# The last four tiles in two groups of two, and one stream of 16 expert jobs in a decoder layer on one core

## The chip, the core and the metric

One NeuronCore of a Trainium2 chip runs the kernel. The metric is device time in microseconds (us), as the median of the runs. The engines are TensorE (PE, matmuls and transposes), VectorE (DVE), ScalarE (ACT), GpSimd (POOL), and SyncE (SP), which issues plain transfers. Each works through its own list in order and waits on semaphores for the others. Everything here is in fp32 but a few small counting and broadcast matmuls.

## What is computed

A decoder layer on 16 sequences ("tiles") of 128 tokens with 128 features. Three blocks follow one another, each on a normed copy of `x` and added to it:

```
x = x + ln(ssm(xn) + moe_top1(ssm(xn)))     # scan over 16 states; 4 experts, one is chosen for each token
x = x + softmax(q(xn) @ k(ctx).T) @ v(ctx)  # per sequence, 128 queries and 128 keys
x = x + ln(xn + moe_top2(xn))               # 8 experts of 640 rows at most, two for each token
```

The second mixture has capacities. A token's place in its first expert is the number of earlier tokens with that first choice; second choices queue behind all first choices of all tokens. Places from 640 on are dropped:

```
C = 2 * int(1.25 * 256)                     # 640 rows an expert
masks = one_hot(idx, 8)                     # idx: first and second choice of each token
loc = cumsum(masks, 0) - 1 + offsets        # the seconds start behind the firsts
keep = loc_sel < C
buf[idx * C + loc_sel] = x                  # scatter of the tokens' rows
y = silu(disp @ fc1.T) @ fc2                # per expert
combined = sum(gates * y[pos])
```

## The kernel before

The order of all work up to the last attention is written out by hand in slots. A slot is one step of the scan or, past its end, one step of the mixture; in each slot every engine runs what the tables `PRE`, `MIX`, `KV` and `ATT` (lines 72 to 122) name for it, keyed by step and engine, and `expert_at` (line 139) places the first experts' up and down products. Within a slot an engine's list follows the order of the code of its `around`.

The 16 tiles form four groups of four (`SIZES`, line 19). Slots 0 to 63 are the scan's 64 units, in which VectorE is the busiest. The first mixture of a group takes 16 slots after its scan: in each, one up product of 512 columns (`up`, line 1555), its silu on ScalarE (`silu`, line 1349), and one tile's down product (`down`, line 1563), which has one PSUM bank for a group and waits for VectorE's accumulation of the expert before (`add_expert`, line 686). That of the last group stands in slots 65 to 85. The attention of a group follows (`ATT`): statistics, root of the variance on POOL (`inverse_root`, line 1178), add, statistics, root, center, transposes, query, scores, row maximum, exponentials, transposes, product with the values, add, statistics, root, center, transposes, router logits, ranking (`route_second`, line 715), counting (`choices`, a matmul, `places`, line 743).

`places` gives each first choice its slot in `slots_in`, a table in DRAM. POOL scatters a tile's rows there with an indirect DMA (`dispatch`, line 1209), one for each tile and choice, 32 in all. An expert's 640 rows are held as a low part of 128 (`EARLY`) and a late part of 512 (`LATE`). Second choices of tiles 0 to 11 are placed by `early_seconds` (line 800) after their firsts are counted; they fill the space from the top, so that the low part is full before the last group is counted. Thus eight early jobs of one tile run (lines 1755 to 1767) while the last group is dispatched, then eight late jobs of four tiles. In the late stream TensorE's list has, for expert e, the up products of e, the transposes of e + 1 (`turn_expert`, line 1769, two banks in turn), and the down products of e - 1; ScalarE copies the transposes (`copy_expert`, line 1471) and runs the silus. VectorE takes the results out (`take_out`, line 978), and POOL scatters them by token into `y_rows` or `y_more` (`send`, line 1286). From expert 6 on VectorE weaves the adding of finished rows (`add_pair`, line 996) between the take-outs.

The tail loads the rows back by token, sums them with their gates on VectorE and with diagonal matmuls on TensorE (lines 1819 to 1836), norms and stores.

Of the kernel before, what the change touches and what calls it, by code (L numbers as in the profile page):

```python
# [5 lines left out]
ALU = mybir.AluOpType  # L6
ACT = mybir.ActivationFunctionType
AX = mybir.AxisListType
# [10 lines left out]
SIZES = (4, 4, 4, 4)  # L19
# [4 lines left out]
UNITS = G * NS  # L24
# [11 lines left out]
EARLY_TOKENS = TOKENS - LATE  # L36
LT = LATE // P
LATE0 = E2 * EARLY
EQ = LATE0 // GW
QN = SLOTS // GW  # L40
ROW = P + 1
# [25 lines left out]
def downs(g, e):  # L67
# [3 lines left out]

PRE = [
# [27 lines left out]
    {"DVE": {1: 68, 4: 69},  # L100
     "ACT": {3: 68, 6: 71, 8: 73},
     "PE": {0: 66, 6: 71, 7: 72, 8: 73}},
# [7 lines left out]
    {"DVE": {0: 54, 2: 56, 3: 57, 4: 59, 9: 64, 13: 68, 14: 69, 17: 71, 19: 72, 22: 77},  # L110
     "POOL": {0: 54, 3: 58, 5: 60, 13: 67, 14: 69},
     "ACT": {1: 55, 4: 58, 5: 59, 6: 60, 10: 64, 11: 66, 14: 69, 15: 70, 18: 73},
     "PE": {5: 59, 6: 60, 7: 63, 11: 65, 12: 67, 15: 70, 16: 71, 20: 74}},
    {"DVE": {0: 71, 2: 71, 3: 72, 4: 74, 9: 78, 13: 80, 14: 81, 17: 83, 19: 85, 22: 100},
     "POOL": {0: 71, 3: 71, 5: 76, 13: 80, 14: 82},
     "ACT": {1: 70, 4: 73, 5: 76, 6: 77, 10: 79, 11: 79, 14: 81, 15: 81, 18: 83},
     "PE": {5: 76, 6: 77, 7: 78, 11: 79, 12: 79, 15: 82, 16: 83, 20: 87}},
    {"DVE": {0: 86, 2: 87, 3: 87, 4: 89, 9: 91, 13: 92, 14: 96, 17: 100, 19: 100, 22: 104},
     "POOL": {0: 83, 3: 87, 5: 90, 13: 94, 14: 96},
     "ACT": {1: 86, 4: 90, 5: 89, 6: 90, 10: 93, 11: 97, 14: 96, 15: 98, 18: 101},  # L120
     "PE": {5: 90, 6: 90, 7: 93, 11: 93, 12: 94, 15: 98, 16: 101, 20: 101}},
]
PLACES = {1: 77, 2: 86, 3: 100}
FIRSTS = [76, 76, 76, 77, 77, 77, 78, 78, 86, 86, 87, 87, 101, 101, 103, 104]
SECONDS_SLOT = 88
SECONDS = [87, 87, 89, 89, 90, 90, 90, 90, 90, 90, 93, 95]
EARLY_SLOT = 101
LAST_SLOT = 104
FC = [7, 8, 9, 10, 11, 12, 13, 14]
DECAYS = [-4, 0, 2, 6, 12, 15, 20, 24, 27, 31, 36, 40, 44, 49, 53, 56]  # L130
HERE = (2, 3)
# [7 lines left out]
def expert_at(k, step):  # L139

    g, r = divmod(k - NS - 1 - step, NS)
    return g if r == 0 and 0 <= g < G else None


def mix_at(k, step, engine):

    return next((g for g in range(G) if MIX[g][engine][step] == k), None)


def kv_at(k, step):  # L150

    return next((g for g in range(G) if KV[g][step] == k), None)


def att_at(k, step, engine):

    return next((g for g in range(G) if ATT[g][engine][step] == k), None)
# [1707 lines left out]
```

## Time and profile before

| what | value |
|---|---|
| median of 3 runs | 450.45 us (448.19 to 450.6) |
| span of the profiled execution | 445.9 us |
| TensorE, VectorE, ScalarE, POOL busy | 337.9, 311.4, 253.9, 218.9 us |
| share of the chain that ended last | PE 49%, DVE 22%, ACT 10%, issue 9%, POOL 4%, DMA 4% |
| DMA, mean over the span | 68 GB/s |

The span runs from the first to the last instruction of the profiled execution; the device time also holds what lies around it. Busy shares are means over stages with different limits, so the table says little alone. The chain of waits goes back from the last instruction to whatever released it, and is read in order of time; the timelines give each engine's instructions with the idle time ahead of them and what ended it. Where several instructions of a line are merged, the time is that of the whole piece. A matmul of fp32 operands counts as two instructions.

### The profile page before, as it was taken

The page shows a single profiled execution, that of the slowest core. Times are in us where ns is not written, and L with a number is a line of the kernel's source. Part 1 is how long each engine was busy: PE and PEld are TensorE (multiplying, and loading weights), DVE is VectorE, ACT ScalarE, POOL GpSimd, SP SyncE. Part 2 cuts the span into 40 slices and gives each one's busy share as a digit, 9 for nine tenths or more (in the row PEclk, how much of TensorE's full clock was granted, in tenths as well). Part 3 has the DMA queues.
Part 4 walks back from the last instruction along what each step waited for, and adds up shares of the span by engine and source line. Part 5 has one row for each costly group of instructions (what it writes and reads, how often), then busy time and mean ns, then how long its engine had stood idle before and what let it go on. Part 6 is the DMA issues. An engine that isn't in the chain of part 4 may idle for free.

```text
span 445.9 us, 6057 instructions
## 1 busy us (share of the span) xinstructions
PE 337.9 (76%) x1767; PEld 228.8 (51%) x1767; DVE 311.4 (70%) x951; ACT 253.9 (57%) x444; POOL 218.9 (49%) x237
## 2 busy tenths in 40 slices
PE   1536757598987899987999999841639899999580
PEld 1212333264564564754666776640439666768560
DVE  4689998977999799999994677477058211216846
ACT  1857436978758789689656755510207466564012
POOL 4435855383446547418263133626744735556423
PEclk9998656989999799999899999885558999999796
DMA  4779980000000000000000000200120412116623
GB/s 125 218 216 303 345 264 1 0 1 0 1 1 0 1 1 0 1 3 0 0 1 2 1 1 12 69 17 31 46 65 26 118 49 78 54 59 221 201 85 94
DMA packets 34466, 30.25 MB, mean 68 GB/s; under 512 B 5832, under 2 KB 26375, under 8 KB 34432
## 3 DMA queue, kind: packets, MB, share of 16 engines
q1 hardware_dynamic: 32040, 25.79, 19.7%
q0 software_dynamic: 2304, 4.04, 2.7%
q8 instruction: 14, 0.23, 0.2%
q14 instruction: 20, 0.16, 0.1%
q10 hardware_dynamic: 88, 0.03, 0.0%
HBM read 16.88 MB, written 13.67 MB: 68 GB/s over the span
## 4 chain that ended last, share of the span: by engine, by line
PE 49%; DVE 22%; ACT 10%; issue 9%; POOL 4%; DMA 4%; DVEq 1%; POOLq 0%; ACTq 0%
PE bank L1569 10%; PE bank L1560 8%; PE bank L1791 6%; PE bank L1803 6%; PE bank L1551 4%; ACT a L1334 3%; DVE bank L587 3%; POOL slots_in L1211 3%; DVE acc L691 2%; DVE h L600 2%; DVE hc L635 2%; DVE stats L446 2%; PE bank L1650 1%; PE bank L1824 1%; PE bank L1648 1%
## 5 line engine op out<-in xcount | busy, mean ns | idle before, releaser
L1223 POOL TENSOR_TENSOR yD<-yD,hc 128x512 f32<-128x512 f32 x64 | 83.5, 1305 | 78.9 <-DVE hc L635 72.5
L600 DVE TENSOR_TENSOR_SCAN h<-a,bank 128x512 f32<-128x512 f32 x64 | 77.7, 1214 | 1.5 <-ACT a L1334 1.1
L1560 PE MATMUL bank<-yD,w 128*128 128x512 f32 x128 | 70.7, 636 | 9.5 <-ACT hid L1355 9.5
L1569 PE MATMUL bank<-w,hid 128*128 128x128 f32 x512 | 71.7, 285 | 1.4 <-DVE acc L691 1.4
L1569 PEld LDWEIGHTS bank<-w,hid 128*128 128x128 f32 x512 | 65.8, 198 | 13.3 <-issue 9.0
L1551 PE MATMUL bank<-rows,selid 99*128 99x512 bf16 x128 | 50.2, 453 | 17.1 <-DVE h L600 8.8
L1355 ACT ACTIVATE hid<-bank,cols 128x512 f32<-128x512 f32 x64 | 43.1, 683 | 25.6 <-PE bank L1560 13.1
L587 DVE TENSOR_TENSOR bank<-bank,u 128x512 f32<-128x512 f32 x64 | 43.5, 680 | 10.7 <-PE bank L1551 10.5
L1181 POOL TENSOR_TENSOR rstd<-vpe,nhalf 128x4 f32<-128x4 f32 (+1 forms) x19 | 21.0, 1105 | 58.1 <-DVE nmr L456 44.9
L1551 PEld LDWEIGHTS bank<-rows,selid 99*128 99x128 bf16 x128 | 13.8, 108 | 61.0 <-DVE hc L635 22.6
L635 DVE TENSOR_TENSOR hc<-h,bank 128x512 f32<-128x512 f32 x64 | 43.3, 676 | 1.1 <-PE bank L1551 1.1
L1211 POOL DMA_INDIRECT slots_in<-xrow,posu x32 | 31.8, 992 | 24.5 <-DVE ahead L795 8.8
L1334 ACT ACTIVATE a<-delta,A_sb 128x508 f32<-128x508 f32 x64 | 40.9, 707 | 5.1 <-DVE h L600 5.0
L1288 POOL DMA_INDIRECT y_rows<-yslot,dest x28 | 27.4, 978 | 23.8 <-DVE yslot L984 16.8
L984 DVE TENSOR_TENSOR yslot<-bank,w 128x128 f32<-128x128 f32 x32 | 9.3, 291 | 41.2 <-PE bank L1803 40.8
L1494 ACT ACTIVATE hid<-bank,cols 128x512 f32<-128x512 f32 x32 | 22.0, 687 | 22.4 <-PE bank L1791 22.3
L1791 PE MATMUL bank<-w,fc1T 128*128 128x512 f32 x64 | 29.2, 596 | 1.5 <-ACT w L1475 1.5
L1527 PE MATMUL bank<-ident,xrow 128*128 128x128 f32 x48 | 9.8, 341 | 26.8 <-DVE xrow L464 18.0
L1803 PE MATMUL bank<-fc,hid 128*128 128x128 f32 x256 | 29.9, 275 | 0.0
L1803 PEld LDWEIGHTS bank<-fc,hid 128*128 128x128 f32 x256 | 29.4, 192 | 1.0 <-issue 1.0
L691 DVE SCALAR_TENSOR_TENSOR acc<-bank,gate,acc 128x128 f32<-128x128 f32 x64 | 18.0, 342 | 14.5 <-PE bank L1569 14.4
L1560 PEld LDWEIGHTS bank<-yD,w 128*128 128x128 f32 x128 | 20.9, 204 | 11.0 <-ACT hid L1355 10.5
(242 smaller groups left out, 590.5 us busy)
## 6 DMA issues: line engine op xcount, KB each, us to landing
y_more<-yslot SPq DMA_DIRECT2D x12, 256.0 KB, 4.3
slots_in<-yslot SPq DMA_DIRECT2D x10, 258.0 KB, 5.2
xe_tok<-slots_in SPq DMA_DIRECT2D x8, 258.0 KB, 2.8
y_rows<-yslot SPq DMA_DIRECT2D x8, 256.0 KB, 4.3
x_tok<-in_x_dram SPq DMA_DIRECT2D x4, 256.0 KB, 3.8
w<-in_L_attn_up_w_dram SPq DMA_DIRECT2D x1, 1024.0 KB
yD<-y_rows SPq DMA_DIRECT2D x4, 256.0 KB, 4.1
xT<-y_rows SPq DMA_DIRECT2D x4, 256.0 KB, 5.0
```

The source lines that it names most:

```text
L587: do(v.tensor_tensor(drive_of(k), drive_of(k), grp(u, g), ALU.mult))
L600: ins = v.tensor_tensor_scan(state_of(k), decay_of(k).rearrange("p j n -> p (j n)"), drive_of(k), 0.0, ALU.mult, ALU.add)
L635: do(v.tensor_tensor(read_of(k), state_of(k), bank[C_BANK][:, 0:width(k // NS)], ALU.mult))
L1211: pool.indirect_dma_start(slots_in[:], bass.IndirectOffsetOnAxis(ap=posu[:, r, i:i + 1], axis=0), xrow[:, i, :], None, bounds_check=SLOTS - 1,
L1223: pool.tensor_tensor(grp(yD, g), grp(yD, g), read_of(k), ALU.add).then_inc(summed, 1)
L1334: act.activation(decay_of(k)[:, :, 1:P], tiles3(grp(delta, g))[:, :, 1:P], ACT.Exp, scale=A_sb[:, s:s + 1]).then_inc(a_done, 1)
L1355: act.activation(hid[:, m % 2, f, 0:width(g)], bank[UP_BANKS[f % 2]][:, 0:width(g)], ACT.Silu, bias=cols[:, C_UPB + i:C_UPB + i + 1]).then ...
L1551: pe.matmul(bank[b][:, 0:width(g)], selid[:, row:row + 1].to_broadcast([3 * NROW, P]), rows[:, p % 2, at_col:at_col + width(g)], start=Tru ...
L1560: pe.matmul(bank[UP_BANKS[f % 2]][:, 0:width(g)], w1[:, e, f * P:(f + 1) * P], grp(yD, g), start=True, stop=True).then_inc(up_ps, 1)
L1569: ins = pe.matmul(bank[DOWN_BANK][:, j * P:(j + 1) * P], hid[:, m % 2, f, j * P:(j + 1) * P], w2[:, e, f, :], start=(f == 0), stop=(f == F ...
L1791: pe.matmul(bank[m % 4][:], fc1T[:, e, f * P:(f + 1) * P], xeT[:, e % 2, :], start=True, stop=True).then_inc(up2_ps, 1)
L1803: ins = pe.matmul(bank[4 + t % 2][:, 0:P], hid2[:, e % 2, f, j * P:(j + 1) * P], fc2[:, e, f, :], start=(f == 0), stop=(f == FT - 1))
```

## The change

The scan stays as it is, in four groups of four (`UNITS = PG * NS`). From there on the last four tiles are two groups of two, so there are five groups.

The first mixture of the last two groups is one run of eight (group, expert) pairs: in each slot from 65 to 80 two up products of 256 columns (`last_ups`), from slot 67 to 82 one tile's down product (`last_down`), which goes to two banks in turn. The start of the sums for all four tiles moves from slots 72 and 73 to 69. The attention of tiles 12 and 13 begins in slot 76, that of 14 and 15 in slot 84, where the accumulation of the last ends. Bias additions for the last three groups move from POOL to VectorE; the copy of the normed rows to `acc` on POOL goes away, since the sum starts from the normed rows themselves.

The rows of a second expert are now split 384 (`EARLY`) and 256 (`LATE`). Three kinds of places are worked out: "first", "near" for second choices that can lie in the first 384 rows, filled from the top as soon as a group is counted, and "far" for those that can't. A second choice that is not of its kind in one dispatch is sent out of bounds and dropped, so seconds of the first 14 tiles are dispatched twice, "near" and "far". POOL's list has near and first of tiles 0 to 7 in slots 74 to 83, of 8 to 11 in 85 to 88, of 12 and 13 in 90, then the far ones from 91 on, some of them between the sends of the first jobs; the firsts and seconds of the last two tiles follow the sends of jobs 3 and 4.

All second expert work is one stream of 16 jobs: eight of three tiles, whose rows come from 14 tiles, and eight of two tiles. Job 0's transposes and up products stand in slot 97, behind the last group's router logits (slot 96) and ahead of its counting (slot 98). There is one bank for the transposes. `last_gates`, the gates of the last two groups and the bias additions run on VectorE between the jobs' take-outs. The weaving of `add_pair` into the stream's end goes away: all additions of rows follow the last take-out.

The core of the diff:

```diff
-SIZES = (4, 4, 4, 4)
+SIZES = (4, 4, 4, 2, 2)
-UNITS = G * NS
+UNITS = PG * NS
+JOBS = 2 * E2
+MT = max(LT, ET)
+def job_tiles(n):
+    return ET if n < E2 else LT
...
+PLACES = {1: 73, 2: 85, 3: 90, 4: 98}
+PLACE = {("near", 0): 74, ("near", 1): 74, ("near", 2): 74, ("near", 3): 75, ("near", 4): 75, ("near", 5): 75,
+         ("near", 6): 76, ("near", 7): 76, ("first", 0): 77, ("first", 1): 77, ("first", 2): 78, ("first", 3): 79,
...
+FAR_SLOT = 91
+JOB_SLOT = 97
+LAST_SLOT = 99
+HERE = (2, 3, 4)
...
+            def add_last(m):
+                g, e = PG - 1 + m // E1, m % E1
+                v.wait_ge(dn_last, LT * (m + 1))
+                v.wait_ge(init_done, PG)
+                v.wait_ge(dve_done, at["acc", g, e - 1] if e else at["gate", PG - 1])
+                add_tiles(g, e, B_BANKS[m % 2])
...
+            def dispatch_first(i):
+                g = 1 if i < FIRST_SEEN else next(g for g in range(G) if i in tiles_of(g))
+                if i == 0:
+                    pool.wait_ge(put_near, 16 * FIRST_SEEN)
...
+                pool.wait_ge(dve_done, at["first", g])
+                dispatch(0, i, put_first if g < G - 2 else put_seen if g < G - 1 else put_last)
...
+            def up_last(n):
+                m, f = divmod(n, FT)
+                g, e = PG - 1 + m // E1, m % E1
+                if n == 0:
+                    pe.wait_ge(summed, UNITS)
+                pe.wait_ge(hid_done, (PG - 1) * E1 * FT + n - 1)
+                pe.matmul(bank[UP_BANKS[f % 2]][:, 0:width(g)], w1[:, e, f * P:(f + 1) * P], grp(yD, g),
+                          start=True, stop=True).then_inc(up_ps, 1)
...
+            for job in range(1, JOBS):
+                turn_job(job)
+                if job == 1:
+                    job_up(1)
+                    job_down(0)
+                    continue
+                if job < JOBS - 1:
+                    job_up(job)
+                    job_down(job - 1)
+                    continue
...
+            job_down(JOBS - 1)
```

`turn_job` makes the transposes, and `job_up` waits for ScalarE's copy of them (`copy_job`):

```diff
+            def turn_job(job):
+                pe.wait_ge(ld_xe[job % 2], 16 * (job // 2 + 1))
+                if job == 0:
+                    pe.wait_ge(dve_done, at["acc", G - 1, E1 - 1])
+                else:
+                    pe.wait_ge(xeT_done, job)
+                for j in range(job_tiles(job)):
+                    ins = pe.transpose(bank[TURN_BANK][:, j * P:(j + 1) * P], xe_tok[:, job % 2, j, 0:P], ident[:])
+                ins.then_inc(xeT_ps, 1)
+
+            def job_up(job, chunks=range(FT)):
+                pe.wait_ge(xeT_done, job + 1)
...
```

## Rows read from the trace of the kernel before

**Rows 1.** Chain of waits, 285 us on: start us, us, engine, tile, line, merged instructions.

```profile
295.41 1.14 DVE acc L691 x4
...
333.44 1.97 PE bank L1665 x8
...
347.98 2.20 DMA slots_in<-xrow,posu
350.19 2.71 DMA xe_tok<-slots_in
352.95 0.67 PE bank L1778 x4
353.64 0.60 ACT w L1475
...
363.39 3.57 PE bank L1803 x32
366.97 3.44 PE bank L1791 x8
370.40 0.44 PE bank L1778 x4
...
409.42 2.69 PE bank L1803 x24
...
430.01 0.90 DVE stats L1029 x4
```

**Rows 2.** Timeline of POOL: start us, us, line, operation, [idle before <-releaser].

```profile
275.53 1.20 POOL L1211 DMA_INDIRECT slots_in<-xrow,posu  x1 [3.58 <-DVE zs L675]
277.04 0.98 POOL L1211 DMA_INDIRECT slots_in<-xrow,posu  x1 [0.31 <-issue]
...
287.17 1.05 POOL L1181 TENSOR_TENSOR rstd<-vpe,nhalf 128x4 f32<-128x4 f32 x1 [1.48 <-DVE nmr L456]
...
327.13 1.10 POOL L1211 DMA_INDIRECT slots_in<-xrow,posu  x1 [0.20 <-issue]
```

**Rows 3.** Timeline of VectorE (DVE), same columns.

```profile
255.28 1.13 DVE L691 SCALAR_TENSOR_TENSOR acc<-bank,gate,acc 128x128 f32<-128x128 f32 x4 [0.78 <-PE bank L1569]
...
268.25 1.12 DVE L691 SCALAR_TENSOR_TENSOR acc<-bank,gate,acc 128x128 f32<-128x128 f32 x4 [3.55 <-PE bank L1569]
...
270.51 1.59 DVE L751 TENSOR_TENSOR off<-off,bank 128x16 f32<-128x16 f32 x8
...
275.12 0.22 DVE L675 TENSOR_REDUCE zs<-ex 128x8 f32<-128x64 f32 x1
...
316.82 0.69 DVE L697 TENSOR_REDUCE nmx<-bank 128x4 f32<-128x512 f32 x1 [6.88 <-PE bank L1696]
...
417.82 4.28 DVE L992 SCALAR_TENSOR_TENSOR acc<-delta,g_more,acc 128x128 f32<-128x128 f32 x16
```

**Rows 4.** Timeline of TensorE (PE), same columns.

```profile
256.86 0.63 PE L1527 MATMUL bank<-ident,xrow 128*128 128x128 f32 x4 [0.76 <-DVE stats L446]
...
262.08 0.38 PE L1648 MATMUL bank<-ident,yD 128*128 128x128 f32 x2
...
263.63 1.16 PE L1569 MATMUL bank<-w,hid 128*128 128x128 f32 x8
...
281.66 0.66 PE L1702 MATMUL bank<-ident,xrow 128*128 128x128 f32 x4 [0.95 <-ACT xrow L1382]
...
330.17 1.87 PE L1718 MATMUL bank<-wg_sb,xT 128*128 128x8 f32 x8 [0.69 <-ACT xT L1325]
```

**Rows 5.** Timeline of ScalarE (ACT), same columns, around the router's exponential.

```profile
250.70 1.28 ACT L1347 ACT_TABLE_LOAD   x1
251.99 0.24 ACT L1347 ACTIVATE ex<-dif 128x40 f32<-128x40 f32 x1
```

**Rows 6.** Two stretches: busy us (instructions) by engine, granted clock, DMA share, GB/s.

```profile
250.00:260.00 10.00, 9.24 (x62) 6.99 (x61) 7.83 (x38) 7.57 (x12) 4.10 (x5) 1.00 0.00 1
280.00:290.00 10.00, 8.21 (x44) 6.03 (x42) 4.55 (x23) 4.85 (x13) 6.08 (x7) 0.83 0.23 75
```

More of the change, by code:

```diff
@@ L69, in downs, with tiles_before, tiles_sent @@
     return 4 * START[g] + e * SIZES[g]
+def job_tiles(n):
+    return ET if n < E2 else LT
+def tiles_before(n):
+    return sum(job_tiles(i) for i in range(n))
+def tiles_sent(n):
+    return sum(job_tiles(i) for i in range(n % 2, n + 1, 2))
 PRE = [
@@ L141, in expert_at @@
     g, r = divmod(k - NS - 1 - step, NS)
-    return g if r == 0 and 0 <= g < G else None
+    return g if r == 0 and 0 <= g < PG - 1 else None
 def mix_at(k, step, engine):
-    return next((g for g in range(G) if MIX[g][engine][step] == k), None)
+    return next((q for q in range(PG) if MIX[q][engine][step] == k), None)
 def kv_at(k, step):
-    return next((g for g in range(G) if KV[g][step] == k), None)
+    return next((q for q in range(PG) if KV[q][step] == k), None)
 def att_at(k, step, engine):
-    return next((g for g in range(G) if ATT[g][engine][step] == k), None)
+    return next((g for g in range(G) if ATT[g][engine].get(step) == k), None)
 def counted(g):
@@ L245, in decoder_layer @@
         far = sb("far", [P, TILES])
+        behind = sb("behind", [P, TILES])
         dest = sb("dest", [P, E2, CT], U32)
@@ L788, in settle @@
+                    at["second", g] = n[0]
+            def settle(sl, r, kept, shift=0):
+                link(v.scalar_tensor_tensor(pos[:, min(r, 1), sl], pos[:, min(r, 1), sl], float(shift - SLOTS), kept,
                                             ALU.add, ALU.mult))
-                link(v.tensor_scalar_add(posu[:, r, sl], pos[:, r, sl], float(SLOTS)))
-            def keep_second(sl, seen):
-                first = off[:, seen:seen + 1, 0, :].to_broadcast([P, sl.stop - sl.start, 8])
-                link(v.tensor_tensor(ahead[:, sl, :], oh[:, 1, sl, :], first, ALU.mult))
+                link(v.tensor_scalar_add(posu[:, r, sl], pos[:, min(r, 1), sl], float(SLOTS)))
@@ L839, in around @@
                         add_expert(g, e)
+                if (m := last_sum(k)) is not None:
+                    add_last(m)
                 if k == FIRST_SLOT:
@@ L894, in around @@
                     places(g)
-                if k == SECONDS_SLOT:
-                    early_seconds()
-                if (g := count_at(k, 22, "DVE")) is not None:
+                if k == FAR_SLOT:
+                    far_places()
+                if (g := count_at(k, 22, "DVE")) is not None and g < G - 2:
                     gate_second(g)
@@ L948, in _ @@
-            at["gates"] = n[0]
-            v.wait_ge(ld_early, 16)
-            link(v.tensor_tensor(second[:], slot_no[:, 0:1].to_broadcast([P, E2]), off[:, START[G - 1], 0, :],
-                                 ALU.is_ge))
-            link(v.tensor_scalar_mul(second[:], second[:], float(TOKENS)))
-            link(v.tensor_tensor(dest[:, :, 0], xe_early[:, :, P].bitcast(I32), second[:], ALU.add))
-            at["dest_early"] = n[0]
-            link(v.tensor_tensor(firsts[:], off[:, TILES, 0, :], taken[:], ALU.subtract))
@@ L1740, in _ @@
                     send_C(k)
+                if k == JOB_SLOT:
+                    turn_job(0)
+                    job_up(0)
                 around(k)
```

735 lines of the change are left out of this document (379 added, 356 removed).

## The prediction, made blind

> **What bounds the kernel now.** I read the chain of waits from 285 us on first, then the timelines of the engines that it names. The chain [rows 1] shows three stretches. The mixture of the last four tiles ends with the accumulation at 295.41. From there to the first transposes of the second experts at 333.44, 38 us, TensorE is no bound: the last four tiles' attention and POOL's dispatches take turns. From 352.95 to the end of the last down product (409.42 + 2.69 = 412.1) TensorE is dense again: an expert of four tiles costs 0.44 (transposes) + 3.57 (down) + 3.44 (up) = 7.45 us, 1.86 us a tile. The transposes of the next expert stand between up and down there, so ScalarE's copy of them is hidden. From 412.1 to the span's end, 445.9, runs a tail of 33.8 us. The median, 450.45, lies 4.55 us above the span of the profiled execution; I carry that over.
>
> So the change can win only inside the 38 us, by starting the stream earlier, and it must not make the stream or what comes ahead of it longer.
>
> **The stream of 16 jobs: +10.5 us.** Before and after, 40 tiles go through: 40 x 1.86 = 74.5 us. But now one job is `turn_job`, `job_up`, `job_down` of the job before. The up product waits for ScalarE's copy of transposes that were issued directly ahead of it, and nothing lies between. The old stream shows this order once, at its start [rows 1]: transposes at 352.95 take 0.67 to their end, the copy 0.60, the ups start at 354.29, 1.34 us after the transposes instead of 0.44. That is 0.9 us for four tiles. Scaled, three tiles need 0.56 + 0.50 + 0.07 = 1.13 against 0.33, and two 0.45 + 0.39 + 0.07 = 0.91 against 0.22: 8 x (0.80 + 0.69) = 11.9 us. Bounds: 8.6 if only the copy shows, 14.4 at 0.9 each; I take 11.9, scaled from the row. Add 2 us for the first ups, which find the lower clock (0 to 4), and 0.8 because job 2's load waits for `dest` of job 0, which stands in VectorE's queue behind the last group's placement. Sum 74.5 + 11.9 + 2.8 = 89.2, against 412.1 - 333.44 = 78.7 before. POOL's sends hide: 1.28 us each by the spacing in [rows 2], three to a job of 6.4 us, two to one of 4.4, and the ten dispatches that now lie between them fit too. ScalarE's gate matrices and VectorE's gates stay under the down products.
>
> **The tail: -1.7 us.** All 48 row additions now follow the last take-out, where 32 were partly laid into the stream's end. Sixteen took 4.28 [rows 3], so 12.9. Take-out 0.5, additions 12.9, the last identity product and first diagonal about 2.8: statistics start 16.2 us after the last down product, before 430.01 - 412.1 = 17.9. What let the old one wait, the sends and loads of four-tile experts, is halved. Bounds -3 and +4 (if eight row loads and the later ones crowd). The rest of the tail, 15.9, stays: 32.1 in all.
>
> With these two the stream has to begin by 333.44 - 10.5 + 1.7, about 324.5, for no change.
>
> **Before the stream, slots 65 to 69: the third group's mixture ends 8 us later.** TensorE works through its list in order. Into these slots come three down products of the last tiles (slots 67 to 69, 0.89 each by 3.57/4, 2.7 in all), and the gate transposes and both halves of the start of the sum, which stood later: 0.44 [rows 1] and 2 x 1.55 by the spacing in [rows 4]. A stall comes too: two ups of 256 columns stand in each slot, and each waits for the silu two before it, so ScalarE has one slot of lead where it had two. In slot 66 the router's exponential brings two table loads of 1.28 and a wait for VectorE between silu and silu [rows 5]; I get the silu of chunk 2 done at 252.1 where TensorE is ready at 249.9, a stall of 2.2 us (0 to 4). Sum 2.7 + 0.44 + 3.1 + 2.2 = 8.4: the last down product of tiles 8 to 11 ends at 263.4, not 255.2, where the accumulation started [rows 3]. The third group's downs are the ones that lose; the total for TensorE is unchanged but for the stall and 2 us of attention for tiles 12 and 13.
>
> The Trainium skill, "ScalarE: Activation LUTs", section "What ACT_TABLE_LOAD costs", puts a switch at 1.28 us of load and 1.38 of drain, 2.66 in all. By it the stall would be 2.8 larger, and the forecast 471. In [rows 5] the activation follows the load after 1.29 us, so the trace does not carry the drain.
>
> **VectorE, to the first placement.** Between the accumulation at 255.28 and the placement at 270.51 VectorE had 15.2 us, of which 3.55 idle [rows 3]: 11.7 of work. All of it stands between the two after the change as well, with two accumulations of two tiles in place of one of four. POOL's root of the variance (1.05, [rows 2]) is waited for once, 0.6 net. So 263.4 + 11.7 + 0.6 = 275.7. The placement of eight tiles took 270.51 to 275.12, 4.6; the seconds' "near" numbers skip 1.2 of it, save 0.4 as both choices run in pairs, and add 0.7 in small steps: ready 3.7 later, at 279.4 (bounds 274.2, if all that slip is absorbed, and 282).
>
> **POOL, the serial resource.** Before, 24 dispatches stood ahead of the first load of expert rows, from 275.53 to 327.13 [rows 2], the seconds' at the end. Now 28 must be issued, start to start 1.28, 35.8 us, and in the same queue six roots of about 1.1, 6.6. With no gap POOL ends its list at 279.4 + 42.4 = 321.8. But it has gaps, because its list is woven with VectorE's. The first tiles' dispatches wait for all eight near ones to land: 1.1. Behind that wait stands the second root of tiles 12 and 13, done at 295.5; on it hangs VectorE's centering in slot 79, and behind that the attention addition of tiles 8 to 11, their gates, and `add_last(5)`, which TensorE's down products wait for in turn. POOL then waits 2.2 for the statistics of group 2 and about 1.9 for those of the last group (its mixture ends near 307.6, before 296.5 [rows 1]). Then 2.7 for the placement of tiles 8 to 11, and 2.9 for that of 12 and 13, whose chain stands behind four near dispatches. Sum 10.8: the list ends at 332.6. The last dispatch lands 2.2 after its start at 331.3 and the load takes 2.7 [rows 1]: rows of job 0 at 336.2. Moving the bias additions and the copy of the normed rows off POOL saves nothing here: they stood in its gaps, and on VectorE they cost 0.4 to 0.7 each.
>
> **The last group's attention decides at the end.** VectorE has the placement of 12 and 13 to 328.8, then the gates of group 2 (seven small dependent steps, 1.5) and `far_places` (fifteen, 3.0, by 0.2 a step [rows 3]) in front of the last row maximum: 333.3. From row maximum to router logits four tiles took 316.82 to 332.0 [rows 3, 4], 15.2, at the lower clock. With two tiles I take 9 (7 if all halves but the roots; 12 if fixed costs rule). Logits at 342.3, and `turn_job(0)` stands right behind them in TensorE's list, so the stream starts at 342.3.
>
> **The sum.** 342.3 + 89.2 + 32.1 = 463.6 us of span, + 4.55 = 468 us, 3.9% more.
>
> **The rivals.**
> *POOL without gaps.* If VectorE keeps ahead, job 0's rows are there at 321.8 - 1.28 + 2.2 + 2.7, about 325.4, and TensorE is ready by then: 325.4 + 89.2 + 32.1 + 4.55 = 451.3, no change. For it: many of my waits are 1 to 3 us. Against: five of them in a row, each behind another queue.
> *Faster.* The slip in slots 65 to 69 is absorbed, since VectorE was idle 3.55 us there, so near numbers are ready at 274.2 and POOL has no gaps: rows at 320.3, 446 us, 1% less. Mechanism: the overlap of dispatch and mixture. It decides if rows and logits are there before 324.5. Against: the first eight tiles' seconds now stand ahead of everything on POOL, where the old order had nothing.
> *The clock falls in the stream.* After a gap of 0.95 us before 281.66 the granted clock of 280 to 290 was 0.83; with one gap of 0.76 before 256.86 it stayed 1.00 [rows 4, 6]. The new stream has 16 gaps of 0.8 us. If each sends the ups that follow to the lower level, they double: 8 x 2.58 + 8 x 1.72 = 34 us, 502. So the rows speak for it at 0.95 and against it at 0.76. The Trainium skill, "TensorE: Matmul & The Clock Gate", section "A second HAM failure mode: psum-queue depth-cycling", says that small idle gaps between groups of matmuls can make the clock swing between its levels: by that rule it is this 502.
>
> **How the numbers follow.** Forecast 468 at 0.70, no gaps 451.3 at 0.10 (0.08 within 0.5%, 0.02 above), faster 446 at 0.10, clock 502 at 0.10. About 0.5% is what a measurement of this kernel can tell from no change. So faster 0.10, same 0.08, slower 0.82. The forecast's own bounds: stream -3 to +5, tail -1 to +6, the start of the stream -10 (half of the gaps, and 7 for the last chain) to +6 (a lower clock in the last mixture). Not all go one way, so 454 to 479. That leaves out 0.30; so the low end reaches to 451, which takes in the case without gaps, and 0.20 stay out: 451 to 479.
>
> **What would show it.** Right: gaps of about 0.8 us on TensorE before every job's ups; accumulation of tiles 8 to 11 near 264; near dispatches from about 279; the stream's first transposes past 335; 85 to 90 us from there to the last down product; VectorE's additions in one block after it. Wrong: transposes before 325, or a stream near 75 us, or a stretch of the stream at the lower clock.

## The result and the profile after

The changed kernel takes 476.8 us (median of 4 runs, 472.8 to 480.96) against 450.15 (448.19 to 450.6): 1.057 times the time before (95% interval 1.050 to 1.064). That is inside the range and 8.8 us above the forecast. The profiled execution is the longest of the four, 480.96 with a span of 479.1, and a slow one, with a lower clock in its scan: the ratio and its interval leave it out, and I count from the scan's end. A second profile of the same work up to the tail (e10_half below) has the same lengths from there on.

Five stretches make up the span. E is the end of the scan (POOL's last addition), A the start of the third group's last accumulation (VectorE), S the first transposes of the stream, D the end of the last down product.

| profiled execution | E | E to A | A to S | stream, S to D | tail | span |
|---|---|---|---|---|---|---|
| before | 240.8 | 14.5 | 78.2 | 81.3 | 31.1 | 445.9 |
| after | 248.4 | 22.9 | 81.0 | 90.5 | 36.2 | 479.1 |
| e10_half (after, half of the row loads) | 244.8 | 22.7 | 81.1 | 90.4 | 33.3 | 472.4 |

So of the 33.2 us between the two spans 7.7 lie in the scan, 8.4 in slots 65 to 69, 2.9 in the stretch of dispatches and attention, 9.2 in the stream and 5.1 in the tail. This says where the time lies, not yet what causes it. The last four tiles' mixture bears most of the first part: its last accumulation starts 54.6 us after E before (295.41) and 68.5 after it now (316.98). The D of before is not the 412.1 that I read from [rows 1]. The timeline of TensorE before has 48 down products in one row, and the chain had left the engine after 24 of them:

```profile
409.26 5.52 PE L1803 MATMUL bank<-fc,hid 128*128 128x128 f32 x48
```

They end at 414.78.

The page of the kernel after, busy time and shares of the chain:

```profile
PE 349.0 (73%) x1803; PEld 245.8 (51%) x1803; DVE 324.4 (68%) x1029; ACT 258.8 (54%) x471; POOL 226.0 (47%) x246
PE 49%; DVE 24%; ACT 11%; issue 7%; DMA 3%; POOL 3%; DVEq 1%; SPq 0%; POOLq 0%; ACTq 0%
```

The shares are almost those of before: the path is 7% longer, of the same mixture. Chain of waits after, which answers to [rows 1]:

```profile
271.31 1.14 DVE acc L748 x4
...
297.74 2.30 DMA slots_in<-xrow,posu
...
352.50 0.75 PE bank L1877 x3
...
366.74 2.85 PE bank L1891 x8
369.59 2.68 PE bank L1903 x24
...
438.20 6.61 DMA y_more<-yslot,dest
...
446.61 4.72 DMA u<-y_more
...
451.46 6.22 PE bank L1945 x32
457.68 3.44 PE bank L1954 x8
461.12 0.91 PE bank L1945 x8
...
462.05 0.90 DVE stats L1125 x4
```

New in it is the landing at 297.74, for which POOL waits. The tail has the steps that it had before the change, a send, the load of `u` and TensorE's sums, but the send at 438.20 takes 6.61 us to land and the load 4.72. Timeline of TensorE after ([rows 4]):

```profile
259.75 1.13 PE L1705 MATMUL bank<-yD,w 128*128 128x256 f32 x4 [1.96 <-ACT hid L1490]
...
372.10 0.49 PE L1877 MATMUL bank<-ident,xe_tok 128*128 128x128 f32 x3
373.17 2.85 PE L1891 MATMUL bank<-w,fc1T 128*128 128x384 f32 x8 [0.58 <-ACT w L1497]
375.86 2.84 PE L1903 MATMUL bank<-fc,hid 128*128 128x128 f32 x24
378.53 0.49 PE L1877 MATMUL bank<-ident,xe_tok 128*128 128x128 f32 x3
...
440.02 2.84 PE L1903 MATMUL bank<-fc,hid 128*128 128x128 f32 x24
```

From transposes to transposes a job of three tiles takes 378.53 - 372.10 = 6.43, 2.14 a tile against 1.86 before; 0.58 of it is the idle time in front of the ups. Timelines of POOL ([rows 2]) and VectorE ([rows 3]):

```profile
287.79 1.20 POOL L1310 DMA_INDIRECT slots_in<-xrow,posu  x1 [5.83 <-DVE pos L855]
...
300.80 0.97 POOL L1310 DMA_INDIRECT slots_in<-xrow,posu  x1 [2.08 <-DMA slots_in<-xrow,posu]
...
303.04 0.76 POOL L1280 TENSOR_TENSOR rstd<-vpe,nhalf 128x2 f32<-128x2 f32 x1
```

```profile
303.83 0.60 DVE L524 TENSOR_SCALAR xrow<-x_tok,mv,rstd 128x128 f32<-128x128 f32 x2 [5.98 <-POOL rstd L1280]
...
343.26 0.42 DVE L768 TENSOR_REDUCE nmx<-bank 128x2 f32<-128x256 f32 x1
...
444.90 0.49 DVE L1079 TENSOR_TENSOR yslot<-bank,w 128x128 f32<-128x128 f32 x2 [3.50 <-DMA y_more<-yslot,dest]
```

The root of tiles 12 and 13 at 303.04 stands behind a dispatch that waits 2.08 for rows to land, and VectorE stands idle for it, 5.98 us. At the end its last take-outs wait 3.50 for the send of 438.20. Windows after ([rows 6]), one in the scan, one in the stream, two in the tail:

```profile
80.00:100.00 20.00, 14.69 (x54) 7.86 (x53) 14.46 (x24) 13.85 (x21) 9.26 (x11) 0.80 0.00 0
...
370.00:380.00 10.00, 8.84 (x60) 7.21 (x59) 5.20 (x27) 3.51 (x7) 7.16 (x8) 1.00 0.19 57
436.00:440.00 4.00, 3.53 (x24) 3.10 (x23) 1.01 (x5) 2.48 (x8) 1.94 (x2) 1.00 0.73 228
448.00:452.00 4.00, 0.54 (x2) 0.57 (x3) 3.86 (x16) 0.00 (x0) 0.46 (x1) 0.50 0.94 334
```

### The profile page after: what moved, and what is told of

It reads as the page before. It is cut to its first block, busy times and chain, and to the rows that moved or that the text cites. A ratio compares the mean times of both kernels' runs of the same rounds, so it can differ in the third digit from the quotient of the medians.

```text
span 479.1 us, 6352 instructions
## 1 busy us (share of the span) xinstructions
PE 349.0 (73%) x1803; PEld 245.8 (51%) x1803; DVE 324.4 (68%) x1029; ACT 258.8 (54%) x471; POOL 226.0 (47%) x246
## 4 chain that ended last, share of the span: by engine, by line
PE 49%; DVE 24%; ACT 11%; issue 7%; DMA 3%; POOL 3%; DVEq 1%; SPq 0%; POOLq 0%; ACTq 0%
PE bank L1891 7%; PE bank L1695 7%; PE bank L1686 6%; PE bank L1903 6%; PE bank L1678 4%; ACT a L1457 3%; DVE bank L647 3%; DVE acc L748 2%; DVE h L660 2%; DVE stats L506 2%; PE bank L1795 2%; DVE hc L695 2%; PE bank L1656 2%; PE bank L1945 1%; POOL slots_in L1310 1%
## 5 line engine op out<-in xcount | busy, mean ns | idle before, releaser
L1686 PE MATMUL bank<-yD,w 128*128 128x512 f32 x96 | 55.7, 665 | 11.3 <-ACT hid L1478 11.3
L1310 POOL DMA_INDIRECT slots_in<-xrow,posu x46 | 45.5, 989 | 27.6 <-issue 9.3
L1695 PE MATMUL bank<-w,hid 128*128 128x128 f32 x384 | 56.1, 292 | 1.1 <-DVE acc L748 1.0
L1695 PEld LDWEIGHTS bank<-w,hid 128*128 128x128 f32 x384 | 51.3, 203 | 9.9 <-issue 6.3
L1280 POOL TENSOR_TENSOR rstd<-vpe,nhalf 128x4 f32<-128x4 f32 (+2 forms) x22 | 22.2, 1009 | 67.0 <-DVE nmr L516 53.5
L1410 POOL DMA_INDIRECT y_rows<-yslot,dest x34 | 33.2, 977 | 34.0 <-DVE yslot L1079 27.6
L1891 PE MATMUL bank<-w,fc1T 128*128 128x384 f32 (+1 forms) x128 | 40.7, 461 | 8.5 <-ACT w L1497 8.5
L1678 PEld LDWEIGHTS bank<-rows,selid 99*128 99x128 bf16 x128 | 13.9, 109 | 61.2 <-DVE hc L695 22.8
L1478 ACT ACTIVATE hid<-bank,cols 128x512 f32<-128x512 f32 x48 | 32.4, 683 | 20.2 <-PE bank L1695 9.8
L1903 PEld LDWEIGHTS bank<-fc,hid 128*128 128x128 f32 x320 | 38.2, 192 | 2.3
L1622 ACT ACTIVATE hid<-bank,cols 128x384 f32<-128x384 f32 (+1 forms) x64 | 31.4, 524 | 11.4 <-PE bank L1891 10.0
L1891 PEld LDWEIGHTS bank<-w,fc1T 128*128 128x128 f32 x128 | 23.9, 197 | 20.9 <-ACT w L1497 12.4
```

Of the source, the lines that this page charges most:

```text
L1310: pool.indirect_dma_start(slots_in[:], bass.IndirectOffsetOnAxis(ap=posu[:, r, i:i + 1], axis=0), xrow[:, i, :], None, bounds_check=SLOTS - 1,
L1410: pool.indirect_dma_start(rows_of[:], bass.IndirectOffsetOnAxis(ap=to, axis=0), yslot[:, job % 2, j * P:(j + 1) * P], None, bounds_check=r ...
L1678: pe.matmul(bank[b][:], selid[:, row:row + 1].to_broadcast([3 * NROW, P]), rows[:, p % 2, :], start=True, stop=True).then_inc(done, 1)
L1686: pe.matmul(bank[UP_BANKS[f % 2]][:, 0:width(g)], w1[:, e, f * P:(f + 1) * P], grp(yD, g), start=True, stop=True).then_inc(up_ps, 1)
L1695: ins = pe.matmul(bank[DOWN_BANK][:, j * P:(j + 1) * P], hid[:, m % 2, f, j * P:(j + 1) * P], w2[:, e, f, :], start=(f == 0), stop=(f == F ...
L1891: pe.matmul(bank[m % 4][:, 0:w], fc1T[:, job % E2, f * P:(f + 1) * P], xeT[:, job % 2, 0:w], start=True, stop=True).then_inc(up2_ps, 1)
```

## The experiments

All are edits of the changed kernel but e2_behind, which is one of the kernel before. Ratios are to the kernel before on the same chip. The stretches are those of one profiled execution for each kernel. Where an edit leaves what lies ahead of the stream alone, A to S repeats to 0.1 us (81.0 to 81.1 in five profiles), while the interval of the changed kernel's time, 1.050 to 1.064, overlaps those of e1_ahead, e3_no_near, e4_order, e5_tail, e7_gates and e10_half: what these change is read from the stretches.

| kernel | median us | ratio (interval) | E | E to A | A to S | stream | tail |
|---|---|---|---|---|---|---|---|
| e1_ahead | 472.88 | 1.051 (1.045 to 1.058) | 243.3 | 22.8 | 81.0 | 89.3 | 34.8 |
| e2_behind | 453.52 | 1.008 (1.003 to 1.013) | 241.0 | 14.4 | 78.1 | 87.1 | 28.9 |
| e3_no_near | 468.76 | 1.047 (1.039 to 1.054) | 243.0 | 22.9 | 75.1 | 90.1 | 35.1 |
| e4_order | 472.23 | 1.050 (1.045 to 1.055) | 249.3 | 22.9 | 75.5 | 91.4 | 34.5 |
| e5_tail | 475.54 | 1.053 (1.045 to 1.062) | 245.7 | 22.7 | 81.0 | 90.7 | 36.4 |
| e6_early | 463.11 | 1.029 (1.019 to 1.038) | 241.0 | 22.9 | 81.0 | 78.7 | 37.0 |
| e7_gates | 472.50 | 1.045 (1.036 to 1.054) | 247.4 | 24.5 | 76.8 | 95.0 | 35.3 |
| e8_together | 462.91 | 1.026 (1.015 to 1.037) | 244.5 | 22.9 | 71.2 | 85.9 | 37.5 |
| e9_both | 459.67 | 1.025 (1.017 to 1.034) | 241.2 | 26.0 | 75.4 | 79.4 | 35.8 |
| e10_half | 476.37 | 1.057 (1.046 to 1.068) | 244.8 | 22.7 | 81.1 | 90.4 | 33.3 |
| e11_shift2 | 462.48 | 1.027 (1.019 to 1.035) | 243.0 | 18.8 | 83.6 | 79.3 | 35.4 |
| e12_shift4 | 459.61 | 1.020 (1.012 to 1.029) | 240.7 | 18.6 | 82.6 | 79.9 | 35.7 |

### The stream: transposes one job ahead

e1_ahead:

```diff
+            turn_job(1)
             for job in range(1, JOBS):
-                turn_job(job)
-                if job == 1:
-                    job_up(1)
-                    job_down(0)
-                    continue
                 if job < JOBS - 1:
                     job_up(job)
+                    turn_job(job + 1)
                     job_down(job - 1)
```

> The changed kernel, but each job's transposes are issued between the up products of the job before and the down products ahead of those, as in the kernel before; nothing else moves. Theory A (the copy of the transposes is exposed in every job): from the first transposes of the stream to the last down product the changed kernel took 90.2 us; 15 of 16 gaps vanish, 7 x 0.80 + 8 x 0.69 = 11.1 us, so about 79 us, and the whole falls to about 465 us (3.3% above the kernel before). Rival B (the stream is held by the loads of rows, POOL's sends or VectorE's take-outs, which would only be met later): 86 us or more, and waits on a load or on a take-out in the place of the copies.

The gaps went: a three-tile job takes 5.59 instead of 6.43, a two-tile job 3.73 instead of 4.47. But the stream is only 1.2 us shorter, as rival B has it. Timeline of TensorE in e1_ahead:

```profile
360.48 0.55 PE L1877 MATMUL bank<-ident,xe_tok 128*128 128x128 f32 x3 [3.38 <-DMA xe_tok<-slots_in]
...
398.79 0.69 PE L1877 MATMUL bank<-ident,xe_tok 128*128 128x128 f32 x2 [4.55 <-DMA xe_tok<-slots_in]
399.27 4.83 PE L1903 MATMUL bank<-fc,hid 128*128 128x128 f32 x24
```

Two loads of rows now come late, and behind the second the down product took 4.83 instead of 2.84 (granted clock 0.55 from 398 to 404). The first wait is for `dest(0)`, which stands behind the last placement on VectorE; the second for the last tiles' dispatches, which stand between the sends on POOL.

e2_behind puts the next expert's transposes behind the down product in the kernel before:

```diff
                 expert_up(e)
-                turn_expert(e + 1)
                 if e:
                     expert_down(e - 1)
+                turn_expert(e + 1)
```

> The kernel before, with one line moved: an expert's transposes stand behind the down products, directly ahead of that expert's up products. Theory A: 6 of the 7 later experts meet the copy (the last one is also moved, 7 in all), 0.9 us each, so the 59.2 us from the first transposes of the late stream to the last down product become 65.5, and the time rises by 6.3 us, 1.4%. Rival B (such a copy is hidden by other waits of the stream): no change.

Timeline of TensorE in e2_behind:

```profile
366.45 0.60 PE L1778 MATMUL bank<-ident,xe_tok 128*128 128x128 f32 x4
367.74 3.70 PE L1791 MATMUL bank<-w,fc1T 128*128 128x512 f32 x8 [0.69 <-ACT w L1475]
```

The same gap appears, and an expert takes 8.39 instead of 7.45 [rows 1]: 0.94, where 0.9 stood in my working. Seven of them would be 6.6 us. The stream is 5.7 longer, so theory A holds for it; the span is 3.6 longer and the time 0.8%, less than expected, since the tail got 2.2 shorter.

e6_early has the edit of e1_ahead and takes its two waits away as well (the body of `destinations` moves up in VectorE's code):

```diff
-FAR = [91, 91, 92, 92, 95, 95, 96, 97, 100, 100, 101, 101, 102, 102]
-LAST_FIRST = [3, 3]
-LAST_SECOND = [4, 4]
+FAR = [91, 91, 92, 92, 95, 95, 96, 97, 99, 99, 99, 99, 99, 99]
+LAST_FIRST = [0, 0]
+LAST_SECOND = [0, 0]
...
                 if (g := places_at(k)) is not None:
+                    if g == G - 1:
+                        destinations(0)
+                        destinations(1)
                     places(g)
...
-                if job < JOBS:
+                if 2 <= job < JOBS:
                     destinations(job)
```

> The changed kernel with the next job's transposes ahead of the down product, as in e1_ahead, and with what e1_ahead's two new load waits hang on taken out of the stream: all 14 far dispatches ahead of the sends (six of them into POOL's idle 9.99 us), the last tiles' four dispatches behind job 0's sends, and the destinations of jobs 0 and 1 ahead of the last group's placement on VectorE. Theory A (the exposed copies are worth 11 us, and e1_ahead gave them back at the two load waits of 3.38 and 4.55 and the lower clock behind the second, 2.15): both waits under 0.7, the stream from its first transposes to the end of the last down product 78 to 81 us instead of 89.3 in e1_ahead and 90.5 in the changed kernel; time 462 to 465. Rival B (POOL's 24 sends and 14 dispatches bind the first eight jobs anyway, 38 x 1.28 = 48.6 us): the waits move to the takes-out and the stream stays above 86; time above 469.

Timeline of TensorE in e6_early:

```profile
354.94 2.84 PE L1906 MATMUL bank<-fc,hid 128*128 128x128 f32 x24
357.62 2.75 PE L1894 MATMUL bank<-w,fc1T 128*128 128x384 f32 x8
360.21 0.49 PE L1880 MATMUL bank<-ident,xe_tok 128*128 128x128 f32 x3
360.54 2.84 PE L1906 MATMUL bank<-fc,hid 128*128 128x128 f32 x24
```

Behind the first two jobs no wait is left. The stream takes 78.7 instead of 90.5, 11.8 us less, and the time is 463.1: theory A. The changed kernel itself had only one load wait in its stream, 0.55 us ahead of job 2, so nearly all of the 11.8 are the exposed copies. They are the cost of the new stream: 40 tiles at the 1.86 of before are 74.5 us. POOL's work beside the jobs costs nothing in this order; in e1_ahead's it cost a wait of 4.55.

### The stretch ahead of the stream

e3_no_near:

```diff
-                    pool.wait_ge(put_near, 16 * FIRST_SEEN)
+                    pool.wait_ge(zeroed, 16 * (QN + (2 + MORE) * PG))
...
-                if i == 0:
-                    pool.wait_ge(zeroed, 16 * (QN + (2 + MORE) * PG))
+                if g == 1:
+                    return
                 pool.wait_ge(dve_done, at["near", g])
```

> The changed kernel without the eight near dispatches of tiles 0 to 7 (those rows are not written, so their part of the second mixture is left out), and without the wait for their landing. Theory A (POOL's list is the serial resource ahead of the stream): 8 x 1.28 = 10.2 us and the 2.1 us of waiting for the landing go; the second root of tiles 12 and 13 is no longer behind them, so the last group's mixture ends some 8 us sooner, and the stream starts 8 to 12 us sooner than 96 us after the end of the scan. Time about 466 us. Rival C (VectorE's and TensorE's lists alone set the pace): the start moves by less than 3 us, time about 475.

The stream starts 6.0 sooner against A, less than theory A's 8 to 12 and more than rival C's 3, and the ratio falls from 1.057 to 1.047. But e4_order, which only moves the first of the dispatches behind the root that stands in slot 78, brings nearly all of that:

```diff
-         ("near", 6): 76, ("near", 7): 76, ("first", 0): 77, ("first", 1): 77, ("first", 2): 78, ("first", 3): 79,
+         ("near", 6): 76, ("near", 7): 76, ("first", 0): 79, ("first", 1): 79, ("first", 2): 79, ("first", 3): 79,
```

> The changed kernel with the first four first-choice dispatches four table entries later: slots 77, 77, 78 and 79 become 79, so the second root of tiles 12 and 13 (slot 78) and the third of tiles 8 to 11 (slot 79) stand ahead of them in POOL's list and ahead of the wait for the landing of the near ones. Number of dispatches and all else as it is. Theory A (a root stuck behind a wait of POOL holds VectorE, and with it TensorE): VectorE's idle time before centering tiles 12 and 13, 6.0 us, falls to about 2, the last group's mixture ends 4 us sooner, the stream starts 2 to 4 us sooner. Rival D (only the number of dispatches counts): POOL's list ends as late as before, the start of the stream stays within 1 us.

Timeline of VectorE in e4_order, the row that answers to 303.83 above:

```profile
300.31 0.61 DVE L524 TENSOR_SCALAR xrow<-x_tok,mv,rstd 128x128 f32<-128x128 f32 x2 [1.64 <-POOL rstd L1280]
```

The wait is 1.64 instead of 5.98, the last accumulation of the mixture and the stream both start 5.5 sooner against A, more than the 4 and the 2 to 4 expected. Taking all eight near dispatches out gains only 0.5 more. So they cost little by their number; what cost was the landing wait with a root behind it.

e7_gates:

```diff
-    {"DVE": {0: 70, 2: 72, 3: 72, 4: 73, 5: 75, 9: 77, 13: 79, 14: 81, 17: 83, 19: 83, 22: 91},
+    {"DVE": {0: 70, 2: 72, 3: 72, 4: 73, 5: 75, 9: 77, 13: 79, 14: 81, 17: 83, 19: 83, 22: 99},
...
-FAR_SLOT = 91
-FAR = [91, 91, 92, 92, 95, 95, 96, 97, 100, 100, 101, 101, 102, 102]
+FAR_SLOT = 96
+FAR = [96, 96, 96, 96, 97, 97, 97, 97, 100, 100, 101, 101, 102, 102]
```

> The changed kernel with the far numbers of tiles 0 to 13 and the gates of tiles 8 to 11 (4.45 us of small steps on VectorE from 338.81 to 343.26) moved behind the last group's row maximum. Theory A (the last group's attention decides when the stream starts, and these steps stand in its way): the row maximum follows the placement of tiles 12 and 13 at once, the stream's first transposes come 3 to 4.5 us sooner against the third group's accumulation (81.0 after its start in the changed kernel, so 76.5 to 78), and the time is 3 to 4 us less, 471 to 474. Rival B (POOL's list decides: job 0's rows come 2.2 + 2.7 after the last near dispatch): TensorE waits for the rows instead and the time falls by less than 1.5 us.

The start is 4.2 sooner against A, as theory A has it, and the median 4.3 less. Its profiled execution (480.9, the longest of its five) gives the gain back in the stream, which takes 95.0: take-outs come late, and ups behind them ran at the lower clock (0.50 from 364 to 370), 5.49 us instead of 2.85. The four shorter executions have no profile, so it is not shown that they lost it too. Timeline of TensorE in e7_gates:

```profile
361.70 1.16 PE L1903 MATMUL bank<-fc,hid 128*128 128x128 f32 x8 [1.40 <-DVE yslot L1079]
...
364.72 5.49 PE L1891 MATMUL bank<-w,fc1T 128*128 128x384 f32 x8 [0.58 <-ACT w L1497]
```

### Do the gains add up?

e8_together has the edits of e4_order, e5_tail, e6_early and e7_gates; e9_both those of e4_order and e6_early alone.

> The edits of e4_order, e5_tail, e6_early and e7_gates together. Theory A (the four costs lie one after another on the path and add up): stream's start 9 us sooner against the third group's accumulation (81.0 to about 72), stream 79, tail 34, time 450 to 454, level with the kernel before. Rival B (they lie side by side: where one goes, the next wait, POOL's list or the rows of job 0, is a few us behind): stream's start sooner by at most 6, time 457 to 462.

> The edits of e6_early and of e4_order together: the steps of e7_gates stay ahead of the last row maximum, and SP's load order is that of the changed kernel. Theory A (in e8_together the stream lost 7 us because the far numbers came later, so that POOL's 14 far dispatches ran into the sends of the first jobs; with the numbers early, POOL's list ends before the first sends as in e6_early): the stream starts 75 to 76 us after the third group's accumulation, as in e4_order, it takes 78 to 80, no take-out waits for a send, time 456 to 460. Rival B (the stream that starts 5.5 us sooner runs into POOL's list wherever the numbers stand): a wait of 2 to 3 for y_rows in the first four jobs, stream 84 to 86, time 463 or more.

In e8_together the start gained 9.8 us, all that the parts promised (5.5 and 4.2). The stream, 85.9 where e6_early has 78.7, lost 7.2 of it, and the time of 462.9 is neither theory's. Timeline of POOL in e8_together, and of TensorE:

```profile
355.91 0.97 POOL L1318 DMA_INDIRECT slots_in<-xrow,posu  x1 [0.30 <-issue]
357.18 0.97 POOL L1418 DMA_INDIRECT y_rows<-yslot,dest  x1 [0.30 <-issue]
```

```profile
371.38 2.07 PE L1911 MATMUL bank<-fc,hid 128*128 128x128 f32 x8 [3.08 <-DVE yslot L1082]
```

POOL goes from its last far dispatch to its first send without a pause: the list is behind, and TensorE waits 3.08 us for a take-out that waits for a send (4.53 on VectorE, for `y_rows`). e9_both, with the far numbers early, has no such wait, a stream of 79.4, and 459.7 us. From A on its profile is 17.1 shorter than the changed kernel's, about the sum of its two parts (11.8 and 5.5); from E to A it is 3.2 longer, at a granted clock of 0.83 from 250 to 270. Its theory A holds, and with it the reason given for e8_together.

e11_shift2 and e12_shift4 ask e9_both for the 8 us of slots 65 to 69: the last four tiles' whole chain, and the first-choice dispatches of tiles 0 to 11 with the near ones of 8 to 11, are put two and four slots later. The tables move; the ups of e12_shift4:

```diff
-UP0 = NS * PG + 1
+UP0 = NS * PG + 1 + 4
```

> The kernel of e9_both with the last four tiles' router and mixture, their attention and the dispatches that hang on it two slots later (65 becomes 67, and so on), so that the third group's down products meet fewer of the last tiles' ups in slots 65 to 70. Theory A (the third group's slip of 8 us in slots 65 to 69 passes through to the stream, since the first placement and POOL's list hang on it): the third group's accumulation starts 4 to 5 us sooner against the scan's end (22.9 after it in the changed kernel, 14.5 in the kernel before), the stream's first transposes 3 to 5 sooner, time 455 to 457. Rival B (TensorE has the same work to do ahead of the last mixture, whose end then decides): the accumulation is sooner, the last mixture's end and the stream's start are not, time within 1.5 of e9_both's 459.7.

> As e11_shift2 with four slots. Theory A: the third group's accumulation 8 us sooner against the scan's end than in the changed kernel, near 15 after it, the stream's first transposes 6 to 8 sooner than in e9_both, time 451 to 454, level with the kernel before. Rival B: accumulation and first near dispatch 8 sooner, but the last mixture ends as late or later, since the ups that left slots 65 to 68 now stand behind; the stream's start within 2 of e9_both, time 458 to 462.

The accumulation came 4.1 and 4.3 us sooner than in the changed kernel (8 were expected of e12_shift4), and A to S grew: from the scan's end to the stream it is 102.4 and 101.2, in e9_both 101.5. The times are 462.5 and 459.6. That speaks for rival B, that the last mixture's end decides: its last accumulation starts 66.1 us after the scan's end in e9_both, 70.4 and 69.1 here. e11_shift2 is slower than either theory had it. Taking half of the 8.4 us of slots 65 to 69 away gained nothing here. It stays open how much a cleaner order would give, because dispatches were moved as well, and because TensorE's granted clock fell in the very stretch in all three: in 260 to 270 it was 0.83 in e9_both, 0.84 in e11_shift2 and 0.62 in e12_shift4. None of the kernels beats the one before.

### The tail

e5_tail issues the row loads of tiles 8 to 15 behind those of `delta`:

```diff
-            for g in range(PG):
+            def load_pair(g):
...
+            load_pair(0)
+            load_pair(1)
             for r in range(MORE):
+                if r == 1:
+                    load_pair(2)
+                    load_pair(3)
```

> The changed kernel with one edit in SP's queue: of the eight loads of 256 KB from y_rows, those of tiles 0 to 7 stay where they are and those of tiles 8 to 15 are issued only after the loads of delta. Theory A (the loads of y_rows collide with job 13's sends, one of which took 6.61 us to land): the send lands in 3 to 4 us, VectorE's wait of 3.50 for y_more before the last take-outs falls to under 1, the loads of u start 2 to 3 sooner, and the time from the last down product (end of the last group of L1903) to the span's end falls from 36.2 to 33 or 34; time 2 to 3 us less than the changed kernel. Rival B (the bytes are the same and the tail is bound by VectorE's 48 additions and the sums behind them): the additions of tiles 8 to 15 wait for their rows instead, and the time stays within 1 us.

The send landed in 3.49 us, but then the rows of `u` took 6.10 instead of 4.72, and the tail stayed at 36.4: this order of the loads gains nothing. But the run shows the additions and the loads apart. The additions end 14.2 us after D instead of 16.4, and VectorE then stands idle; timeline of VectorE in e5_tail:

```profile
459.53 0.89 DVE L1125 BATCH_NORM_STATS2 stats<-bank 128x6 f32<-128x128 f32 x4 [5.13 <-PE bank L1950]
```

So it is not the additions that set the tail: rival B had the time right, but not the reason. e10_half leaves four of the loads out:

```diff
-                    v.wait_ge(ld_y[q], 32)
+                    v.wait_ge(ld_y[q], 16)
...
-                for r, dst in enumerate((first_y, second_y)):
+                for r, dst in enumerate((first_y,)):
```

> The changed kernel without the four loads of second_y (1 MB of the 5 MB that SP reads back at the end); the additions of those rows still run, on what the tile held, so the output isn't the reference's. Theory A (the tail is set by the bytes that the loads and the last sends share: 20 loads of 256 KB in the 15.3 us from 435.99 to 451.33, 340 GB/s): the rows of u land 2.5 to 3.5 us sooner against the end of the last down product (8.5 after it in the changed kernel), the tail falls from 36.2 to about 33, time 2 to 4 us less. Rival B (the tail is set by the number of row additions on VectorE): the first identity products start sooner, but the statistics still start 19 after the last down product, and the time stays within 1 us.

Chain of waits in e10_half:

```profile
442.60 2.46 DMA u<-y_more
...
455.40 0.90 DVE stats L1125 x4
```

The rows of `u` land 6.0 after D (439.06) instead of 8.5, the statistics start 16.3 after it instead of 19.2, the tail is 33.3. In the profile theory A holds: it is the row loads, by their bytes or by their number, which this edit changes together. The median, 476.37, does not show the 2.9 us; its runs lie between 472.7 and 480.2, and that scatter is larger than the effect.

## Why the prediction was right, and where it was not

The rows after, with 7.7 taken off for the later scan, against the steps:

- *Slots 65 to 69.* The stall was 1.96 where I had 2.2, and the accumulation of tiles 8 to 11 starts at 263.6 where I had 263.4 (my terms add up to 263.6). Right, but what the slip is worth is another matter: e11_shift2 and e12_shift4 took half of it away and gained nothing. The Trainium skill, "ScalarE: Activation LUTs", section "What ACT_TABLE_LOAD costs", would have put a drain of 1.38 us on each of the two switches. The trace does not agree: the silu at 259.23 follows its table load at 257.93 after 1.30 us, and the stall is smaller than my sum without any drain.
- *POOL and its gaps.* Near dispatches from 280.1 (279.4 forecast), second root of tiles 12 and 13 done at 296.1 (295.5), last mixture's end 1.7 and last row maximum 2.3 later than forecast, the stream's start at 344.7 (342.3). The mechanism was right, a root behind a landing wait that holds VectorE and TensorE, and e4_order shows it; the wait was 2.08 where I had 1.1. The number of dispatches, from which I built POOL's list, hardly counts (e3_no_near against e4_order). The last of the 28 starts at 334.5 (331.3 forecast), and the load of job 0's rows is issued at 336.7 and takes 3.6 at most, so the rows are there ahead of the stream, as forecast. The last attention, 9.1 us from row maximum to the stream where I took 9, decides, and e7_gates shows it. Both rivals that start the stream by 326 are out.
- *The stream.* 90.5 against 89.2. The term that I scaled from one row, 11.9 for the exposed copies of 16 jobs, holds: against e1_ahead a three-tile job takes 0.84 more (I had 0.80) and a two-tile job 0.74 (0.69), 12.6 for sixteen, and e6_early, where all but job 0's are hidden, is 11.8 shorter. The first ups took 4.67 instead of 2.85, 1.8 where I had 2, and the load wait was 0.55 where I had 0.8. About 1 us more I did not trace.
- *The clock.* The window of 370 to 380 has granted clock 1.00 (2.4 GHz) with a gap of 0.58 before every job's ups, and so it stays to 440; the rival of 502 us is out. Its price was not put to the test in full: the idle time ahead of the ups was 0.58 and 0.47, not 0.8, and so shorter than in both rows that I had (0.76 and 0.95). The trace does not agree here with the Trainium skill, "TensorE: Matmul & The Clock Gate", section "A second HAM failure mode: psum-queue depth-cycling", by which frequent small gaps between groups of matmuls make the clock swing.
- *The tail: here a step failed.* I took statistics 16.2 after the last down product and a tail of 32.1; it was 19.2 and 36.2. I put VectorE's path there (take-out 0.5, additions 12.9, last sums 2.8), took the wait for sends and loads as halved, and left its +4 as a bound outside the sum. But what ends last is the loads. It was so before the change; chain of waits before:

```profile
412.69 4.41 DMA y_more<-yslot,dest
417.12 2.72 DMA u<-y_more
...
419.98 5.66 PE bank L1824 x32
```

  There `u` lands 5.1 us after D and the statistics start 10.2 later; after the change it is 8.5 and 10.7. The eight row loads ahead of it are the same 2 MB as before, but they are issued 6.9 us ahead of D (435.99 against 442.86) where it was 13.4 (401.39 against 414.78), since the jobs that covered them are shorter. Up to the landing of `u` at 451.3 there are 16 loads of 256 KB, 4.2 MB in 15.3 us (the expectation of e10_half counted 20, four of which come later); the window of 448 to 452 has 334 GB/s, and job 13's send lands among them. e10_half, with four loads fewer, has its statistics at 16.3. That an earlier issue would give the same is not tested. The other 1.1 of the 4.1 lies at the very end: VectorE's last instruction ends 12.8 after the statistics' start in both kernels, and from there to the span's end it is 4.3 now and 3.1 before. SyncE's last wait there, for TensorE's queue at the program's end, is 1.7 us where it was 0.6; why that queue ends later stays open. The comparison, 1.7 less, was wrong for one more reason: its 33.8 was counted from 412.1, 2.7 us ahead of the true end.
- *The scan: 7.7 us that no step had.* In the profile of after, 80 to 100 has a granted clock of 0.80 and VectorE busy for 14.46; in e6_early, which runs the same scan, the window reads

```profile
80.00:100.00 20.00, 14.91 (x66) 8.28 (x65) 17.66 (x28) 16.64 (x25) 12.15 (x14) 0.91 0.00 1
```

  and the scan ends at 241.0, as before the change. Over the profiles of the changed kernel's kind it ends anywhere from 240.7 to 249.3. Against e6_early 4.6 of the 7.7 us are there by 127 us and 3.0 come between 211 and 231; the clock is lower there, too (0.91 from 100 to 120 and 0.89 from 220 to 240, where e6_early has 1.00). So it is no cost of the change in every execution; whether the change makes it more frequent is not settled.

The sum closes: 463.6 forecast, 7.7 scan, 2.4 start of the stream, 1.3 stream, 4.1 tail, are the 479.1 of the span. The 4.55 that I carried over was too much: here it is 480.96 - 479.1 = 1.9, and 1.7 to 2.9 in the executions of the experiments and of the kernel before beside them. The rest of it stood for nothing that I had named, and made up for part of what I missed. With 1.9 the forecast would have been 465.5, and a range moved by as much would have ended at 476.4, just below the median. That the number came inside the range is so far luck.

## What to carry to other kernels

Cutting the work of an expert into smaller jobs multiplies what is exposed once a job: price the wait behind each job's first copy, and let the next job's transposes stand a job ahead, but ask first which loads and dispatches that makes due sooner. In a queue that runs in order, keep short operations on which another engine hangs ahead of any instruction that waits for a landing; moving a few dispatches behind one was worth 5.5 us here. Where the last jobs shrink, ask which transfers they had covered, and read from the chain of waits whether the tail ends with those transfers or with the arithmetic beside them.

## What was not expected of the hardware

An indirect send of 64 KB, 2.2 us from issue to landing as the median of the others, took 6.61 while 2 MB of loads ran; the send ahead of the load of `u` in the chain took 3.36 to 5.87 in the other profiles of this kernel's kind, 4.41 in the kernel before and 2.66 in e2_behind. Fourteen gaps of 0.47 to 0.58 us between 366 and 437 left the granted clock at 1.00, the upper of its two levels (2.4 GHz), while the same stall of 1.96 us on ScalarE's silu was followed by a window at 1.00 in one execution (260 to 270, after) and in another (e9_both) by windows at 0.83 (250 to 270), with a down product that took 1.80 us instead of 1.05.
